# First attention's row end one row later, second attention's next row begun beside the sums of the last

### Which function is being tuned?

```python
# first attention (layer 0), h = modulated layernorm of x
z, xBC, dt = split(h @ w_in)
xBC = silu(conv4(xBC)); xh, Bm, Cm = split(xBC)
y = ssd(xh * dt, dt * A, Bm, Cm) + xh * D          # carried state per row
y = y * silu(z)                                    # the gated row
y = y * rsqrt(mean(y * y) + eps) * norm_w
res = y @ w_out
# in this kernel: x = x + gate * (res + h)
# second attention (layer 1)
q, k = elu(rope(h @ Wq)) + 1, elu(rope(h @ Wk)) + 1
S = S * beta + k (x) v;  z = z * beta + k          # scan over positions
y = (q @ S) / (q . z + eps);  res = y @ Wo + bo
# feed-forward of each layer: router, 8 experts of 128 to 512, one shared, top 2
```

### What was edited?

The gated row is written into the place of xs (the convolved x) of that row, and so lives until the next row's in-chunk sum is done: only then come its output projection, its variance and, behind the next row's state, its root and its addition to x. The copy of h into PSUM moves from each row end to the start of first attention, where four 512-wide VectorE operations add `gate * h` to x; the row end keeps two VectorE operations of four. In second attention the next row's q/k projection goes to bank A2 between the third and the fourth head group's sums, its rotation follows on VectorE ahead of the state and the normalisation, and its exponential on ScalarE; q/k have two buffers in turn. All tables of slots are new (two are shown).

```diff
-        res_a = yg[:, 0:D]
+        yg_of = [xs[:, 0:DI // P, r * P:(r + 1) * P] for r in range(B)]
+        res_a, res_h = yg[:, 0:D], (yg, gT)
...
-        qk, qr1, qr2, qm = xs_all[:, 0:512], xs_all[:, 512:1024], xs_all[:, 1024:1536], xs_all[:, 1536:2048]
+        qk_of = [xs_all[:, 0:512], xs_all[:, 512:1024]]
+        qr2, qm = xs_all[:, 1024:1536], xs_all[:, 1536:2048]
...
+                def root(r):
+                    pool.wait_ge(*var_made(blk, r))
+                    if r:
+                        pool.wait_ge(*x_done[1](blk, r - 1))
+                    pool.tensor_tensor(yst[:, 1:2], yst[:, 0:1], minus_half[:, :], ALU.pow).then_inc(root_made.sem, 1)
...
+                        q_exp(r + 1)
...
+                for n in range(2):
+                    w = slice(n * 2 * D, (n + 1) * 2 * D)
+                    dve.wait_ge(*h_raw(blk, n))
+                    dve.tensor_tensor(res_h[n], A[n][:, :], gate_bc[0][:, w], ALU.mult).then_inc(h_read.sem, 1)
+                    dve.wait_ge(*h_read(blk, n))
+                    c.step(dve, blk, dve.tensor_tensor(x_of[0][:, w], x_of[0][:, w], res_h[n], ALU.add))
...
+                def out_row(r):
+                    w = slice(r * D, (r + 1) * D)
+                    bank = A[0] if r < B - 1 else A[3]
+                    dve.wait_ge(*out0_raw(blk, r))
+                    dve.wait_ge(*root_made(blk, r))
+                    c.step(dve, blk, dve.scalar_tensor_tensor(res_a, bank[:, 0:D], yst[:, 1:2], gate_bc[0][:, w],
+                                                              ALU.mult, ALU.mult))
+                    dve.tensor_tensor(x_of[0][:, w], x_of[0][:, w], res_a, ALU.add).then_inc(x_done[1].sem, 1)
...
+                    y = yg_of[r]
                     dve.wait_ge(eb_in.sem, blk * (32 * B) + 32 * (r + 1))
                     dve.wait_ge(*yoff_raw(blk, r))
-                    if r:
-                        dve.wait_ge(*x_done[1](blk, r - 1))
-                    dve.tensor_tensor(yg, A[0][:, :], eb[:, :], ALU.mult).then_inc(eb_used.sem, 1)
+                    dve.wait_ge(*xd_made(blk, r))
+                    dve.tensor_tensor(y, v3_(A[0][:, :], DI // P), v3(eb, DI // P), ALU.mult).then_inc(eb_used.sem, 1)
                     dve.wait_ge(*eb_used(blk, r))
-                    dve.wait_ge(*xd_made(blk, r))
-                    c.step(dve, blk, dve.tensor_tensor(yg, yg, xd[:, :], ALU.add))
+                    c.step(dve, blk, dve.tensor_tensor(y, y, v3(xd, DI // P), ALU.add))
                     yield
                     dve.wait_ge(*ydiag_raw(blk, r))
-                    c.step(dve, blk, dve.tensor_tensor(yg, yg, A[2][:, :], ALU.add))
-                    dve.tensor_tensor(yg, yg, sz[:, :], ALU.mult).then_inc(yg_made.sem, 1)
+                    c.step(dve, blk, dve.tensor_tensor(y, y, v3_(A[2][:, :], DI // P), ALU.add))
+                    dve.tensor_tensor(y, y, v3(sz, DI // P), ALU.mult).then_inc(yg_made.sem, 1)
                     dve.wait_ge(*state_faded(blk, r))
                     dve.wait_ge(*dst_raw(blk, r))
...
                                       ).then_inc(state_made.sem, 1)
                     if r < B - 1:
                         decays(r + 1)
+                    if r:
+                        out_row(r - 1)
                     yield
                     if r < B - 1:
                         turned(r + 1)
-                        yield
-                    dve.wait_ge(*out0_raw(blk, r))
-                    dve.wait_ge(*root_made(blk, r))
-                    c.step(dve, blk, dve.tensor_scalar(res_a[:, :], A[2][:, D:2 * D], yst[:, 1:2], None, ALU.mult))
-                    c.step(dve, blk, dve.tensor_tensor(res_a[:, :], res_a[:, :], A[2][:, 0:D], ALU.add))
-                    w = slice(r * D, (r + 1) * D)
-                    c.step(dve, blk, dve.tensor_tensor(res_a[:, :], res_a[:, :], gate_bc[0][:, w], ALU.mult))
-                    dve.tensor_tensor(x_of[0][:, w], x_of[0][:, w], res_a[:, :], ALU.add).then_inc(x_done[1].sem, 1)
+                    else:
+                        out_row(r)
...
+                    o = qk_of[r % 2]
+                    both = A[2][:, :].rearrange("p (h t e) -> p (h t) e", t=2, e=half)
...
+                    if r < B - 1:
+                        turn_qk(r + 1)
...
-                        turn_qk(r + 1)
                         yield
-                    yield
-                    if r < B - 1:
                         scale_qk(r + 1)
+                    yield
...
+                for r in range(B):
+                    for k in range(KD):
+                        o = r % 2 * D + k * P
+                        last = pe.matmul(A[r // 2][:, o:o + P], h[:, k, r * P:(r + 1) * P], ident[:, :], start=True, stop=True)
+                    if r % 2:
+                        last.then_inc(h_raw.sem, 1)
                 yield
                 for m in range(XM):
+                    if m in (1, 2):
+                        pe.wait_ge(*h_read(blk, m - 1))
...
-                    if r >= 2:
-                        pe.wait_ge(*x_done[1](blk, r - 2))
                     for m in range(4):
                         pe.transpose(A[2][:, m * P:(m + 1) * P], xs[:, m, t], ident[:, :])
+                    if r >= 2:
+                        pe.wait_ge(*var_made(blk, r - 2))
...
+                def out_row(r):
+                    bank, sums = (A[0], A[3][:, 2 * P:2 * P + 1]) if r < B - 1 else (A[3], A[1][:, 0:1])
+                    pe.wait_ge(*yg_made(blk, r))
+                    pe.wait_ge(*sq_sum(blk, 2 * r + 1))
+                    if r == B - 1:
+                        pe.wait_ge(*state_made(blk, r))
+                    pe.matmul(sums, gT[:, 0:P], ones[:, 0:1], start=True, stop=True).then_inc(var_raw.sem, 1)
+                    for m in range(DI // P):
+                        last = pe.matmul(bank[:, 0:D], yg_of[r][:, m, :], w_out[:, m, :], start=(m == 0), stop=(m == 3))
+                    last.then_inc(out0_raw.sem, 1)
...
-                    if r:
-                        pe.wait_ge(*var_made(blk, r - 1))
+                    if r >= 2:
+                        pe.wait_ge(*x_done[1](blk, r - 2))
...
-                    if r:
-                        pe.wait_ge(*x_done[1](blk, r - 1))
                     for q in range(NH):
                         o, m = q % 2 * HD, q // 2
                         last = pe.matmul(A[2][o:o + HD, m * P:(m + 1) * P], xdt[:, q * HD:(q + 1) * HD],
                                          v3(seg, NH)[:, q, :], start=True, stop=True, tile_position=(0, o))
                     last.then_inc(ydiag_raw.sem, 1)
+                    if r:
+                        pe.wait_ge(*eb_used(blk, r))
+                        out_row(r - 1)
                     yield
                     if r < B - 1:
                         turned(r + 1)
-                        yield
-                    pe.wait_ge(*yg_made(blk, r))
-                    if r < B - 1:
-                        pe.wait_ge(*xdt_made(blk, r + 1))
-                    for m in range(DI // P):
-                        pe.matmul(A[2][:, D:2 * D], yg[:, m * P:(m + 1) * P], w_out[:, m, :], start=(m == 0), stop=(m == 3))
-                    pe.wait_ge(*sq_sum(blk, r))
-                    pe.matmul(A[0][:, 0:1], gT[:, 0:P], ones[:, 0:1], start=True, stop=True).then_inc(var_raw.sem, 1)
-                    for k in range(KD):
-                        last = pe.matmul(A[2][:, k * P:(k + 1) * P], h[:, k, t], ident[:, :], start=True, stop=True)
-                    last.then_inc(out0_raw.sem, 1)
+                    else:
+                        out_row(r)
...
-                def project(r):
+                def project_qk(r):
+                    t = slice(r * P, (r + 1) * P)
+                    over_d(A[2][:, :], lambda k: h[:, k, t], lambda k: wq[:, k, :]).then_inc(qk_raw.sem, 1)
+                def project_v(r):
                     t = slice(r * P, (r + 1) * P)
                     if r:
-                        pe.wait_ge(*ly_made(blk, r - 1))
                         pe.wait_ge(*lst_made(blk, r - 1))
-                    over_d(A[0][:, :], lambda k: h[:, k, t], lambda k: wq[:, k, :]).then_inc(qk_raw.sem, 1)
                     over_d(A[1][:, 0:D], lambda k: h[:, k, t], lambda k: wv[:, k, :]).then_inc(v_raw.sem, 1)
-                project(0)
+                project_qk(0)
+                project_v(0)
...
+                        if q == 3 and r < B - 1:
+                            project_qk(r + 1)
...
-                        project(r + 1)
+                        project_v(r + 1)
...
-                        last = pe.transpose(A[2][:, m * P:(m + 1) * P], ly[:, m * P:(m + 1) * P], ident[:, :])
+                        last = pe.transpose(A[3][:, D + m * P:D + (m + 1) * P], ly[:, m * P:(m + 1) * P], ident[:, :])
...
-AHEAD0 = [4, 5, 5, 0, 0, 5, 1, 3, 1, 5, 4,
-          3, 0, 0, 0,
-          1, 2, 1, 1,
-          0, 1, 4, 1,
-          5, 0, 4]
-AHEAD1 = [2, 7, 5, 5, 1,
```

(135 more changed lines are left out.)

### What did one profiled run look like?

The page is one execution under the profiler, slowest core; times in us unless marked ns, Lnnn a source line. Parts: engine busy times, 40 slices in busy tenths (PEclk is TensorE's granted clock), DMA queues, the critical chain, the costliest instruction groups (busy, mean ns, idle before and its releaser), DMA issues.

```text
span 1896.0 us, 29498 instructions
## 1 busy us (share of the span) xinstructions
PE 1590.3 (84%) x10204; PEld 1119.7 (59%) x10204; DVE 1260.5 (66%) x3448; ACT 749.0 (40%) x1300; POOL 242.6 (13%) x358
## 2 busy tenths in 40 slices
PE   4676975688997989888997989888998989898868
PEld 3463663456664666556664666556665666565646
DVE  4785774468766787668766787658866787645542
ACT  0314411263444634453444624453344624434332
POOL 2140230002200130002200131002200131000000
PEclk8788997799999999999999999999999999999989
DMA  5131110001211111001101011001111021000010
GB/s 228 32 108 23 47 34 23 11 12 54 51 24 36 31 51 45 23 13 54 51 23 35 26 56 45 23 13 54 50 24 35 21 62 34 23 23 12 1 34 12
DMA packets 70277, 73.92 MB, mean 39 GB/s; under 512 B 4822, under 2 KB 63208, under 8 KB 69355
## 3 DMA queue, kind: packets, MB, share of 16 engines
q1 hardware_dynamic: 66666, 59.28, 9.8%
q0 software_dynamic: 3456, 12.58, 3.5%
HBM read 54.01 MB, written 5.26 MB: 31 GB/s over the span
## 4 chain that ended last, share of the span: by engine, by line
PE 56%; DVE 26%; issue 8%; ACT 8%; DMA 0%; POOL 0%; DVEq 0%; SPq 0%; ACTq 0%; POOLq 0%
PE F L1643 12%; PE F L1619 11%; PE A L1398 7%; PE A L1484 3%; PE F L1662 3%; DVE area_s L1085 2%; PE A L1540 2%; PE A L1549 2%; PE A L1558 2%; ACT hT L738 2%; DVE area_s L1064 2%; PE F L1646 1%; DVE xd L1064 1%; DVE fo L1290 1%; DVE xs L1143 1%
## 5 line engine op out<-in xcount | busy, mean ns | idle before, releaser
L1643 PEld LDWEIGHTS F<-ffn_w,u_ring 128*128 128x128 f32 x2688 | 332.5, 194 | 97.6 <-issue 54.2
L1643 PE MATMUL F<-ffn_w,u_ring 128*128 128x128 f32 x2688 | 357.7, 281 | 28.3 <-DVE rt L1240 17.0
L1619 PE MATMUL F<-gl,ffn_w 128*128 128x512 f32 x672 | 347.1, 643 | 35.2 <-ACT u_ring L871 21.1
L871 ACT ACTIVATE u_ring<-F,ffn_c 128x512 f32<-128x512 f32 x336 | 225.6, 690 | 207.8 <-PE F L1619 206.2
L1619 PEld LDWEIGHTS F<-gl,ffn_w 128*128 128x128 f32 x672 | 123.5, 203 | 168.0 <-issue 98.3
L1290 DVE SCALAR_TENSOR_TENSOR fo<-F,gates,fo 128x128 f32<-128x128 f32 x448 | 125.6, 343 | 95.1 <-PE F L1643 93.4
L1398 PE MATMUL A<-hT,w_in 128*128 128x128 f32 (+1 forms) x704 | 162.1, 381 | 0.0
L696 POOL DMA_DIRECT2D x<-x x24 | 21.0, 874 | 872.7 <-DVE x L1035 681.0
L1398 PEld LDWEIGHTS A<-hT,w_in 128*128 128x128 f32 x704 | 102.5, 206 | 40.5 <-issue 40.3
L1398 PE MATMUL A<-lin_w,hT 128*128 128x512 f32 (+1 forms) x256 | 91.0, 499 | 16.5 <-DVE ygq L1215 16.0
L1484 PE MATMUL A<-w_out,ygq 128*128 128x256 f32 x256 | 66.3, 405 | 28.9 <-DVE th L1094 27.1
(11 more groups left out here) (247 smaller groups left out, 2854.7 us busy)
## 6 DMA issues: line engine op xcount, KB each, us to landing
area_v<-decays SPq DMA_DIRECT2D x24, 512.0 KB, 3.7
x<-x POOLq DMA_DIRECT2D x24, 512.0 KB, 4.6
x<-gate_bias SPq DMA_DIRECT2D x21, 512.0 KB, 3.6
eb<-decays SPq DMA_DIRECT2D x64, 128.0 KB, 3.1
ffn_w<-in_ffn_w SPq DMA_DIRECT2D x2, 3232.0 KB, 16.7
x<-in_x SPq DMA_DIRECT2D x8, 512.0 KB, 3.7
ygq<-decays SPq DMA_DIRECT2D x8, 512.0 KB, 4.3
out<-x SPq DMA_DIRECT2D x8, 512.0 KB, 2.9
```

The costliest lines, as they stand in the source:

```text
L871: act.activation(u[j % RING][:, :], F[j % 2][:, :], ACT.Gelu, bias=ffn_c[y][:, col:col + 1]).then_inc(u_made[y].sem, 1)
L1619: pe.matmul(F[j % 2][:, :], w[:, c0:c0 + P], gl[:, :], start=True, stop=True).then_inc(hid_raw[y].sem, 1)
L1643: last = pe.matmul(F[2 + n % 2][:, t], u[j % RING][:, t], w[:, c0:c0 + L], start=(j == js[0]), stop=(j == js[-1] and not shared))
```

### How long did it take before?

| what | value |
|---|---|
| median of 3 runs | 1895.02 us (1894.11 to 1899.5) |
| profiled execution | 1897.69 us, span 1896.0 us |
| TensorE matmul (PE) busy | 1590.3 us, 84% |
| VectorE (DVE) busy | 1260.5 us, 66% |
| ScalarE (ACT) busy | 749.0 us, 40% |
| GpSimd (POOL) busy | 242.6 us, 13% |
| chain that ended last | PE 56%, DVE 26%, issue 8%, ACT 8% |
| second expert layer, L1643 | 2688 matmul records, 357.7 us |
| first attention's output projection, L1484 | 256 matmul records, 66.3 us |

### What was expected?

The prediction took TensorE to bound the kernel: four waits, 21.7 us in 500 of the loop, some 70 us over eight blocks, half counted as 35 us, so 1895 - 35 = 1860 us, range 1828 to 1898.

### Did it help?

The edit saved 2.7% of the run time.

The kernel after takes 1844.6 us (median of 4 runs, 1840.27 to 1849.72), the kernel before 1897.2 us (median of 4, 1894.11 to 1899.5): 52.6 us less, a ratio of 0.9725 with a 95% interval of 0.9694 to 0.9755. The profiled execution took 1844.69 us, its span is 1842.9 us. Where a repeat of a kernel lies more than 1.5% above its fastest, a ratio is taken without it.

The account below looks back on a forecast made before the run.

Parts of the forecast that it names:

- TensorE bounds the kernel, and only its waits can be won: In a loop stretch TensorE is busy 194.82 of 220 us; with matmuls unchanged, reordering can win the 25 us it waits.
- Four waits of some 70 us over the whole kernel, half of them won, so 35 us: In both attentions, waits of 21.7 us in 500 us of loop, some 70 over eight blocks; half counted, 35 us.
- The output projection a row later no longer waits, and fills the wait for gated rows: First attention: the 9.8 us wait for xdt goes; the moved matmuls, 3.4 us a row, precede the 3.7 us gated-row wait.
- The q/k projection freed of ly, and its rotation moved ahead, shrink the waits of second attention: Second attention: the 3.6 us wait for ly goes, and the 4.6 us wait for scaled q/k should shrink.
- Some waits come back: On VectorE, ly behind rotation and convolution behind the h residual; about 5 us net a block would give 1935 us.
- VectorE's work grows by nothing: VectorE's row of work does not grow, only runs in another order, with four wide operations for eight narrow ones.
- The start adds a few us: First attention alone at the start, TensorE busy 173.29 of 250 us, may give a few us more; left out.

### Why was the prediction right?

The main cause: TensorE waits less for VectorE in both attentions, by two different means; all its waits together fell from 297.2 to 250.3 us. First attention's part gave 20 us of the 52.6 (with its part and its new tables alone the kernel took 1879.92 us, the kernel before 1899.95), by the order itself: with that order on the old tables it took 1869.51 us against 1901.82. Second attention's part gave 35 us (1864.55 us with its part and its tables alone), and only as a pair: its order on the old tables took 1901.06 us, a ratio of 1.0013 to the kernel before, while the new tables of both attentions without the order took 1961.01 us.

- **TensorE bounds the kernel, and only its waits can be won: right.** Matmul records stayed 10204 and busy time 1590 to 1585 us; the waits fell by 46.9 of the 53.1 us by which the span fell.
- **Four waits of some 70 us over the whole kernel, half of them won, so 35 us: the right way, undersized.** Over the whole span the four (the next row's scaled inputs xdt, scaled q/k, gated rows, the normalised result ly) were 27.1 + 23.0 + 20.3 + 16.0 = 86.4 us, not 70. The stretch itself was typical (47.8 us between 470 and 1580 us, 21.5 in 500); but it was scaled by the 0.31 of the second expert layer's records that fall into it, where it is 0.26 of the span, which gives 82. Of the 86.4 us 35.6 are left (13.5 for gated rows, 0.3 for scaled q/k, and 21.8 for the state sums where ly was), so 50.8 went, 59%. The half was a guess without a row behind it, and that the forecast came as near as it did is in part luck. All other waits together grew by 3.9 us.
- **The output projection a row later no longer waits, and fills the wait for gated rows: right, the second half of it barely in the loop.** The 27.1 us for xdt went to none, the wait for gated rows from 20.3 to 13.5 us, whatever the tables. But between 470 and 1580 us the wait for gated rows only went from 8.9 to 7.9 us; most of its fall lies at the ends.
- **The q/k projection freed of ly, and its rotation moved ahead, shrink the waits of second attention: the step that was incomplete.** It was told as a property of the order. On the old tables the same order left 11.2 us of the wait for scaled q/k, but kept 10.7 us for the copy of turned q/k ahead of the scores, raised the issue time at the same place from 1.5 to 12.8 us, and turned 16.0 us for ly into 27.2 us for the state sums; against these stood 12.0 us less for the router's logits: no gain. The wait for the copy shows what a table does. In the kernel before, six of its seven times, 1.5 us each, stand ahead of the second row's scores, one in each loop body. The old table has no feed-forward slot ahead of those scores and five ahead of that row's turned q/k; the new one has two and three, and with the new tables the wait is 1.6 us, with the old order as with the new. Which entries take away the issue time (at the third and fourth rows) was not tried. The prediction did not speak of the tables, and without them it would have been too high: with both orders on the old tables the ratio was 0.9867, some 25 us, from repeats that lay 30 us apart.
- **Some waits come back: right.** Two were feared. Of VectorE being late with ly behind the rotation, 21.8 us for the state sums are left in place of 16.0 for ly. The convolution behind the h residual cost nothing by the order: the wait for the convolved x was 10.2 us before and with first attention's order on the old tables; it became 20.1 with first attention's new tables. What came back with the order and was not named is a wait of 3.4 us for the router's gates, six times, 20.4 us in all. VectorE makes the gates behind the scans, the row end and the next row's xdt, and the scans themselves became slower (below). Against it the wait for the router's logits, 17.0 us before, fell to 1.4: to 5.0 with second attention's order alone, to 13.4 with first attention's.
- **VectorE's work grows by nothing: right in the sum.** It was busy 1260.5 us before and 1263.8 after; in that sum the scans alone grew by 20.3 us, which the prediction did not foresee, and fewer operations (3416 for 3448) made up for most of it.
- **The start adds a few us: right.** First attention alone at the start became 7.0 us shorter (156.1 to 149.1 us), and was left out of the sum.

What stays open: whether first attention's old tables, cut to the new order, with second attention's new ones would beat the change. Alone the two parts gave 29 and 35 us, 64 against 52.6. The two ratios for first attention alone (0.9848 on the cut old tables, 0.9894 on the new) overlap in their intervals, and that pair wasn't run.

### What carries over to other kernels?

A new order of two interleaved streams and the table that interleaves them can be one change: here second attention's order alone gave nothing, the new tables of both attentions alone cost 61 us, and second attention's order with its tables gave 35. It need not be so: first attention's order gave 29 us on the old tables. So when an order frees a wait, look in the chain of that stage for the next wait that stands uncovered, and move the filler there. Size such a change from the waits over the whole span, not from one stretch scaled up (86.4 us against 70 here).

### What did the runs show of the hardware?

**VectorE's scans and GpSimd's multiplication were slower side by side.** The groups of the kernel before (busy us, mean ns of one):

```profile
L1085 DVE TENSOR_TENSOR_SCAN area_s<-area_v,ident 128x256 f32<-128x256 f32 x96 | 75.2, 842 | 0.0
...
L651 POOL TENSOR_TENSOR xd<-xs,mam_c 128x512 f32<-128x512 f32 x32 | 33.4, 1042 | 0.0
```

and of the kernel after:

```profile
L1110 DVE TENSOR_TENSOR_SCAN area_s<-area_v,ident 128x256 f32<-128x256 f32 x96 | 94.4, 1043 | 0.0
...
L655 POOL TENSOR_TENSOR xd<-xs,mam_c 128x512 f32<-128x512 f32 x32 | 42.4, 1324 | 28.4 <-DVE xs L1173 28.4
```

The same scans went from 842 to 1043 ns and the same multiplication from 1042 to 1324 ns, in every run with the new first attention and in none without it. The timelines show what ran beside what (start us, us). In the kernel before, four scans with GpSimd idle, then four beside two sums of GpSimd:

```profile
657.75 2.43 DVE L1085 TENSOR_TENSOR_SCAN area_s<-ygq,ident 128x256 f32<-128x256 f32 x4
...
700.17 3.13 DVE L1085 TENSOR_TENSOR_SCAN area_s<-area_v,ident 128x256 f32<-128x256 f32 x4
```

and in the kernel after, beside the two sums and the multiplication:

```profile
661.44 3.94 DVE L1110 TENSOR_TENSOR_SCAN area_s<-area_v,ident 128x256 f32<-128x256 f32 x4
...
663.41 1.42 POOL L655 TENSOR_TENSOR xd<-xs,mam_c 128x512 f32<-128x512 f32 x1
```

Before, the multiplication came later, behind GpSimd's xdec; the change also puts it ahead of xdec, right behind the sums. In the first row of a block it mostly runs ahead of the scans and takes 1.04 us, with the four scans for instance at 2.46 (3.28 at 84 us, where both start together). The Trainium skill, "GPSIMD Engine Reference", section "Specifications", says that GpSimd's interfaces to the on-chip memory are shared with VectorE and contend with its instructions that have two inputs there; these rows agree. No run here took the multiplication away from the scans, so how much of the 20.4 us wait for gates it makes was not tried; an estimate from these rows is at most 0.8 us (3.94 - 3.13) of each 3.4.

**TensorE's granted clock fell to half behind a pause, and repeats differ with it.** In the kernel after, at the end of a loop body, and 100 us on (stretch, length, PE, weight loads, DVE, ACT, POOL, granted clock, DMA share, GB/s):

```profile
782.00:784.00 2.00, 1.20 (x5) 0.68 (x4) 0.29 (x1) 0.38 (x1) 0.00 (x0) 1.00 0.04 8
784.00:786.00 2.00, 0.00 (x0) 0.00 (x0) 0.56 (x2) 0.00 (x0) 0.82 (x1) 0.63 0.01 4
...
788.00:790.00 2.00, 2.00 (x3) 0.62 (x2) 1.89 (x11) 0.69 (x1) 0.00 (x0) 0.50 0.62 117
...
792.00:794.00 2.00, 2.00 (x17) 1.76 (x16) 1.65 (x6) 1.20 (x2) 0.00 (x0) 1.00 0.03 8
...
894.00:896.00 2.00, 2.00 (x6) 1.68 (x7) 0.00 (x0) 0.26 (x1) 1.07 (x2) 0.50 0.00 0
```

After short waits and 2 us with no matmul at all the clock stands at 0.50 (1.2 GHz) through a busy stretch and only then at 1.00 (2.4 GHz) again. The Trainium skill, "TensorE: Matmul & The Clock Gate", section "What's actually happening", says that the throttled clock is the default and that activity releases it; these rows agree. A pause is not all there is to it: at 894 us the clock stood at 0.50 too, with TensorE counted busy in every stretch from 884 us on, and why is not shown. A wait can cost more than its length: behind one of the 3.4 us waits for gates, which ended near 883.5 us, the clock stood at 0.50 from 884 to 886. With both orders on the old tables the same program took 1861.6 us at a mean clock of 0.948 and 1891.66 us at 0.926, 30 us apart. Before and after the change the profiled means were 0.938 and 0.942 and the busy times 1590.3 and 1585.4 us, so by these the clock made some 5 us of the 52.6 at most.
